# The last stage of an eight-core transformer layer: three attention pairs beside the output work, ordered by a planned clock

### What does this kernel compute?

```python
x = x + attn_a(layernorm(x))      # 16 heads share one 1024-wide score here
x = x + ffn(layernorm(x))
x = x + attn_b(layernorm(x))      # 16 heads of 64, causal
x = x + ffn(layernorm(x))

def attn_b(x):                    # x is (4096, 1024) on a core
    q, k, v = x @ Wq, x @ Wk, x @ Wv               # per head
    y = x + concat_heads(softmax(causal(q @ k.T / 8)) @ v) @ Wo
    return (y - mean(y)) * rsqrt(var(y) + 1e-3) * gamma + beta

def ffn(x):
    s = x @ Win + bin                              # 64 wide
    g = (relu(s[..., None] * W1 + b1) * W2).sum(-1) + b2   # 16 inner terms
    return g @ Wout + bout
```

### What was edited?

The head stage takes five pairs instead of six, with the projections of all pairs still in it; K, Q and V become rings of four, and the projections' weights and squares share memory with what the last stage uses. The last stage holds pairs 5, 6 and 7, its query blocks in the order 0, 2, 3, 1, 6, 5, 7, 4. Its plan comes from a model of the engines' clocks: four lanes (output projection, its norm, the FFN's first part, the FFN's inner and second part) and the transposes of finished units offer their next piece, and the piece that could start first by the model is queued. The rsqrt on ScalarE is a piece apart from the statistics. The multiplication by gamma, the sum with the residual and the FFN's hidden terms run on GpSimd; the residual tiles are a ring of eight, and ScalarE's share of the last FFN's transposed tiles goes to VectorE.

```diff
 NP = 8
-UNITS = ([(p, i) for p in range(6) for i in range(NQ2)]
-         + [(p, i) for i in range(NQ2) for p in (6, 7)])
+HEAD = 5
+NR = 4
+ORDER = [0, 2, 3, 1, 6, 5, 7, 4]
+UNITS = ([(p, i) for p in range(HEAD) for i in range(NQ2)]
+         + [(p, i) for i in ORDER for p in range(HEAD, NP)])
+UNIT = {u: x for x, u in enumerate(UNITS)}
...
+class Stage:
+    PE = {"op": 0.22, "Ftr": 0.13,
+          "Fproj": 0.23, "Fstack": 0.45, "Fout": 0.25, "ctr": 0.25}
+    DVE = {"op": 0.75,
+           "ostat": 1.6, "onorm": 0.85, "Fstat": 3.1, "Faff": 0.85, "Ftr": 0.7, "Fproj": 0.45,
+           "Fmid": 0.5, "Fstack": 0.45, "Fout": 0.7, "ctr": 0.45, "bfin": 1.3}
+    ACT = {"orst": 0.6, "Frst": 0.6}
+    POOL = {"ostat": 2.4, "onorm": 4.8, "Fhid": 0.7}
+    LAG = {"cload": 5.0, "pload": 8.0}
+    HOP = 0.12
...
+    def start(self, it):
+        k = it[0]
+        t = self.ready(it)
+        if t is None:
+            return None
+        if k in self.PE:
+            if self.open is None:
+                t = max(t, self.bank[self.nbank % 2])
+            return max(t, self.pe)
+        if k in self.DVE:
+            return max(t, self.dve)
+        if k in self.ACT:
+            return max(t, self.act)
+        return max(t, self.pool if k in self.POOL else self.pe)
...
+    def fill(self, until, backlog):
+        while True:
+            best = None
+            for n, lane in enumerate(self.lanes):
+                if not lane:
+                    continue
+                it = lane[0][0]
+                k = it[0]
+                if self.open is lane:
+                    at = self.pe
+                elif self.open is not None and k in self.PE:
+                    continue
+                else:
+                    at = self.start(it[:-1] if k in SLICES else it)
+                if at is None or k in self.PE and at + 0.1 >= until or at >= until + 0.8:
+                    continue
+                if k in self.DVE and k not in self.PE and self.dve - self.pe > backlog:
+                    continue
+                if k in self.ACT and at > self.act + 0.05:
+                    continue
+                if best is None or (at, n) < best[0]:
+                    best = (at, n), lane
+            if best is None:
+                return
+            lane = best[1]
+            if lane[0][0][0] in SLICES:
+                self.open = lane
+            self.put(lane[0].pop(0))
+            if not lane[0]:
+                lane.pop(0)
+                if self.open is lane:
+                    self.open = None
...
+    def score(self, g, dur):
+        self.plan.append(("bS", g))
+        self.pe = max(self.pe, self.exp.get(g - 2, 0.0)) + 0.32
+        self.act = max(self.act, self.pe + 0.1) + dur
+        self.exp[g] = self.act
+    def value(self, g, cost, masked, after):
+        self.plan.append(("bAV", g))
+        t = self.exp[g] + (0.7 if masked else 0.1)
+        self.pe = max(self.pe, t, after) + cost
...
+def o_lanes():
+    ops, nrm, ffn, mid = [], [], [], []
+    for k in range(NQ2):
+        ops += [one(0.0, "cload", k), one(0.0, "pload", k, 0), one(0.0, "pload", k, 1)]
+        for t in range(4):
+            ops += [sliced(8, 0.22, "op", k, t, 0), sliced(8, 0.22, "op", k, t, 1),
+                    one(0.0, "ostat", k, t)]
+            if t % 2:
+                nrm += [one(0.0, "orst", k, t), one(0.0, "onorm", k, t - 1),
+                        one(0.0, "onorm", k, t)]
+    for u in range(2 * NQ2):
+        ffn += [one(0.0, "Fstat", "B", u), one(0.0, "Frst", "B", u),
+                one(0.0, "Faff", "B", u, 0), one(0.0, "Faff", "B", u, 1),
+                sliced(4, 0.13, "Ftr", "B", u, 0), sliced(4, 0.13, "Ftr", "B", u, 1),
+                sliced(4, 0.24, "Fproj", "B", u)]
+        for j in range(8):
+            mid += [one(0.0, "Fhid", "B", u, j)]
+            mid += [one(0.0, "Fmid", "B", u, j - 1)] if j else []
+        mid += [one(0.0, "Fmid", "B", u, 7)]
+        mid += [sliced(2, 0.45, "Fstack", "B", u)]
+        mid += [one(0.25, "Fout", "B", u, t, oh) for t in range(2) for oh in range(2)]
+        mid += [one(0.0, "Fstore", "B", u)]
+    return ops, nrm, ffn, mid
...
+    ops, nrm, ffn, mid = o_lanes()
+    st = Stage(plan, [[one(0.0, *z) for _, z in later], mid, ffn, nrm,
+                      ops])
+    ctrs = st.lanes[0]
+    for x in range(HEAD * NQ2):
+        st.done["bfin", x] = 0.0
+    for g in (half, half + 1):
+        st.act += cost[g]
+        st.exp[g] = st.act
+    fin = 0.0
+    for g in range(half, len(STEPS)):
+        x, p, i, kc, n, cnt = STEPS[g]
+        if g + 2 < len(STEPS):
+            st.score(g + 2, cost[g + 2])
+        av = 0.1 + 0.24 * (512 - first_query(g)) / 512.0
+        share = st.left() * cost[g] / sum(cost[g:])
+        st.fill(max(st.exp.get(g + 1, st.pe + 0.6) - av + 0.4, st.pe + share),
+                0.3 if n >= cnt - 2 else 1.5)
+        st.value(g, av, n < 4, fin if n == 0 else 0.0)
+        if n == cnt - 1:
+            st.put(("bfin", x))
+            fin = st.dve + 0.12
+            ctrs.append([("ctr", x)])
+    st.finish()
+    st.rest()
...
+        elif kind == "Fhid":
+            ph, u, j = a
+            b, use = tb.bank["Fproj", ph, u]
+            q.wait_ge(P.f_out[b], use)
+            q.wait_ge(P.d_g, 8 * (NQA + u) + j - 1)
+            q.on(e.tensor_scalar(M.ff[:, 1 + j % 2, :], M.ff[:, 0, :], M.w1p[:, j:j + 1],
+                                 M.nb1p[:, j:j + 1], ALU.mult, ALU.max)).then_inc(P.g_h, 1)
+        elif kind == "onorm":
+            m, t = a
+            xt, y = M.xt[:, 4 * (m % 2) + t, :], M.yt[:, t % 2, :]
+            q.wait_ge(P.d_yg, nth[it])
+            q.on(e.tensor_tensor(y, y, M.gamB, ALU.mult)).then_inc(P.g_yg, 1)
+            q.wait_ge(P.g_xb, nth["ostat", m, t])
+            q.wait_ge(P.g_yg, nth[it])
+            q.on(e.tensor_tensor(xt, xt, y, ALU.add)).then_inc(P.g_x3, 1)
...
+        elif kind == "Fmid" and a[0] == "B":
+            ph, u, j = a
+            n = 8 * (NQA + u) + j
+            if j == 0:
+                b, use = tb.bank["Fstack", *((ph, u - 1) if u else ("A", NQA - 1))]
+                q.wait_ge(P.f_mm[b], use)
+            q.wait_ge(P.d_g, n - 1)
+            q.wait_ge(P.g_h, nth["Fhid", ph, u, j])
+            hb, gb = M.ff[:, 1 + j % 2, :], M.ff[:, 3 + j % 2, :]
+            if j < 2:
+                q.on(e.tensor_scalar(gb, hb, M.w2p[:, j:j + 1], None, ALU.mult)
+                     ).then_inc(P.d_g, 1)
+            else:
+                q.on(e.scalar_tensor_tensor(gb, hb, M.w2p[:, j:j + 1], gb, ALU.mult, ALU.add)
+                     ).then_inc(P.d_g, 1)
...
         elif kind == "onorm":
             m, t = a
             y = M.yt[:, t % 2, :]
-            q.wait_ge(P.gb_in, 32)
-            q.wait_ge(P.a_rstd, tb.rstd["ostat", m, t | 1])
-            q.on(e.scalar_tensor_tensor(y, y, M.mv[:, 0, t % 2, 0:1], M.gamB, ALU.subtract,
-                                        ALU.mult)).then_inc(P.d_yg, 1)
-            q.wait_ge(P.g_xb, nth["ostat", m, t])
-            q.wait_ge(P.d_yg, nth[it])
-            q.on(e.scalar_tensor_tensor(M.xt[:, t, :], y, M.rst[:, 0, 0, t % 2:t % 2 + 1],
-                                        M.xt[:, t, :], ALU.mult, ALU.add)).then_inc(P.d_x3, 1)
+            q.wait_ge(P.a_rstd, tb.rstd["orst", m, t | 1])
+            q.on(e.tensor_scalar(y, y, M.mv[:, 0, t % 2, 0:1], M.rst[:, 0, 0, t % 2:t % 2 + 1],
+                                 ALU.subtract, ALU.mult)).then_inc(P.d_yg, 1)
...
+        elif kind in ("orst", "Frst"):
+            u = 0 if kind == "orst" else 1
+            q.wait_ge(P.d_mv, group["ostat" if kind == "orst" else "Fstat", *a])
+            rstd(u, M.epsa if u else M.epsb)
+            rs += 1
+            rstd2(u, rs).then_inc(P.a_rstd, 1)
...
+        M.K = alloc(sb, "K", [128, NR, S], BF16)
+        M.Q = alloc(sb, "Q", [128, NR, S], BF16)
+        M.VB = alloc(sb, "VB", [128, NR, 32, 2, 66], BF16)
...
+        M.lntB = alloc(sb, "lntB", [128, 2, DM], BF16)
+        M.bt_in = M.K[:, NR - 1, :].rearrange("p (a b) -> p a b", a=4)
...
         with ExitStack() as sp:
             M.BT = alloc(sp, "BT", [128, 8, S], BF16)
+            M.wr = alloc(sp, "wrB", [128, 2, 3, 8, 128], BF16)
+            M.sqB = alloc(sp, "sqB", [128, 4, 512], BF16)
...
+            M.xt = alloc(so, "xtB", [128, 8, DM], F32)
```

More of the change, by code:

```diff
@@ L197, in first_query, with k_pieces @@
     return 128 * j if 0 <= j else 0
-def plan_b(plan):
[L201 to L212, removed]
+def k_pieces(which, p):
+    out = []
+    for n in range(NQ2):
+        out.append(sliced(8, 0.22, "kq", which, p, n))
+        if n % 4 == 3:
+            out.append(one(0.4, "bnorm", which, p, n // 4))
+    return out
@@ new lines, in proj_pieces, with __init__, needs, ready @@
+def proj_pieces(p):
+    v = [sliced(4, 0.46, "bv", p, b) for b in range(8)]
+    out = k_pieces("k", p) + k_pieces("q", p) + v[:1] + [one(0.1, "bound", p)] + v[1:3]
```

(195 more changed lines are left out.)

43 lines of the change are left out of this document (15 added, 28 removed).

### Where does the old version spend its time?

How to read it: one execution, slowest core, us unless ns; L and a number is a source line. 1 busy time by engine, 2 the same in 40 slices (tenths; PEclk the granted TensorE clock), 3 DMA queues, 4 the chain that set the end, 5 groups by cost and what they waited for, 6 DMA issues and landing times.

```text
span 2920.6 us, 54157 instructions; the slowest of 8 cores (2898.0 to 2920.6 us)
## 1 busy us (share of the span) xinstructions
PE 2330.1 (80%) x21482; PEld 1385.9 (47%) x21482; DVE 1310.2 (45%) x2729; ACT 1479.3 (51%) x1933; POOL 209.8 (7%) x360
## 2 busy tenths in 40 slices
PE   5787889899999747899999989899875766676664
PEld 2354555566666424555545454545452323333331
DVE  3266566555554443222222222222215555555667
ACT  2232222222222212788888888888864545454440
POOL 0000000000000000100000000101001111011110
PEclk9998999999999868999999999999987767776775
DMA  8043424111111123000000000000021021202121
GB/s 266 29 97 106 102 69 112 52 66 52 51 51 37 37 89 92 20 7 20 7 20 11 14 22 5 22 7 9 7 81 62 35 76 46 75 33 75 46 75 58
DMA packets 62293, 156.08 MB, mean 53 GB/s; under 512 B 7969, under 2 KB 24353, under 8 KB 61538
## 3 DMA queue, kind: packets, MB, share of 16 engines
q1 hardware_dynamic: 59184, 143.68, 14.7%
q0 software_dynamic: 1024, 8.39, 2.1%
q10 hardware_dynamic: 1842, 0.54, 0.1%
HBM read 110.64 MB, written 58.72 MB: 58 GB/s over the span
## 4 chain that ended last, share of the span: by engine, by line
PE 64%; DVE 18%; ACT 7%; DMA 5%; issue 5%; ACTq 0%; SPq 0%; DVEq 0%
PE SB L871 11%; PE F L820 9%; PE AVB L889 9%; PE AV L769 7%; PE SA L750 6%; PE F L848 5%; PE F L860 4%; ACT attB L1401 4%; DVE bnst L937 3%; PE F L726 3%; DVE ff L1091 2%; DMA CTX<-c_scr 2%; PE F L712 2%; PE F L670 2%; PE F L800 2%
## 5 line engine op out<-in xcount | busy, mean ns | idle before, releaser
L1401 ACT ACTIVATE attB<-SB,negCB 128x1024 bf16<-128x1024 f32 (+3 forms) x1152 | 1133.8, 1046 | 338.3 <-PE SB L871 333.0
L871 PE MATMUL SB<-Q,K 64*128 64x512 bf16 (+3 forms) x2304 | 453.3, 389 | 67.9 <-ACT attB L1401 65.9
L889 PEld LDWEIGHTS AVB<-VB,attB 128*128 128x128 bf16 x8448 | 401.6, 101 | 222.3 <-issue 107.3
L889 PE MATMUL AVB<-VB,attB 128*128 128x65 bf16 x8448 | 475.0, 199 | 7.2 <-DVE ctxn L1207 6.2
L820 PE MATMUL F<-BT,wrB 128*128 128x512 bf16 x1024 | 299.3, 383 | 8.0 <-DVE K L1148 4.3
L1360 ACT ACTIVATE attA<-SA,cst 128x256 bf16<-128x256 f32 x272 | 124.7, 467 | 343.7 <-PE SA L750 339.8
L769 PE MATMUL AV<-Va,attA 128*128 128x512 bf16 x1056 | 285.9, 397 | 0.0
L750 PE MATMUL SA<-qbA,XT 128*128 128x256 bf16 (+1 forms) x2176 | 275.6, 271 | 4.9 <-ACT attA L1360 4.9
L860 PE MATMUL F<-woB,CTX 128*128 128x512 bf16 x512 | 174.5, 463 | 107.2 <-DMA CTX<-c_scr 89.7
L1041 DVE TENSOR_TENSOR asum<-asum,attA 128x256 f32<-128x256 f32 (+1 forms) x256 | 106.7, 417 | 329.2 <-ACT attA L1360 326.2
L750 PEld LDWEIGHTS SA<-qbA,XT 128*128 128x128 bf16 x2176 | 210.3, 99 | 84.0 <-issue 11.3
(11 more groups left out here) (143 smaller groups left out, 2357.3 us busy)
## 6 DMA issues: line engine op xcount, KB each, us to landing
xp<-x SPq DMA_DIRECT2D x64, 512.0 KB, 5.9
xs<-xp SPq DMA_DIRECT2D x32, 512.0 KB, 3.4
xtB<-xs SPq DMA_DIRECT2D x32, 512.0 KB, 4.9
out<-xtB SPq DMA_DIRECT2D x32, 512.0 KB, 3.6
b_scr<-lntA SPq DMA_DIRECT2D x32, 256.0 KB, 2.6
lntB<-b_scr SPq DMA_DIRECT2D x32, 256.0 KB, 3.8
c_scr<-ctxT SPq DMA_DIRECT2D x64, 128.0 KB, 1.8
CTX<-c_scr SPq DMA_DIRECT2D x8, 1024.0 KB, 7.8
```

Source lines behind the costliest of these rows:

```text
L871: mm = e.matmul(M.SB[g % 2][:, h, qo:512], M.K[64 * h:64 * h + 64, p % 3, kc * 128:(kc + 1) * 128], M.Q[64 * h:64 * h + 64, p % 3, q0 + qo ...
L889: mm = e.matmul(M.AVB[:, h, 66 * t:66 * t + 65], M.attB[:, g % 3, h, t * 128:(t + 1) * 128], M.VB[:, p % 3, kc, h, 0:65], start=(n == 0 an ...
L1401: q.on(e.activation(M.attB[:, g % 3, :, qo:512], M.SB[g % 2][:, :, qo:512], AF.Exp, bias=M.negCB[:, 8 * p + i:8 * p + i + 1])).then_inc(P. ...
```

### How long did it take before?

| what | us |
|---|---|
| time, median of 3 | 2918.99 (2917.2 to 3112.71) |
| profiled execution, its time | 2922.1 |
| span of its slowest core | 2920.6 |
| TensorE busy | 2330.1 (80%) |
| ScalarE busy | 1479.3 (51%) |
| VectorE busy | 1310.2 (45%) |
| GpSimd busy | 209.8 (7%) |
| last stage begins | about 2,150 |
| last exponential begins | 2818.98 |

### What happened to the run time?

New time over old: 0.934, so faster.

The changed kernel takes 2728.68 us (median of 4 runs, 2726.74 to 2730.2) against 2923.41 us: a ratio of 0.934, 95% interval 0.9316 to 0.9364. The span of the profiled core is 2725.2 us.

A forecast was written before the change was run, and what follows sets the result against it. TensorE was taken to bound the head stage, no engine the last. Start at 2,033 us plus 740 us (665 for TensorE's work, some 50 for the end, about 25 for masks) gave 2,773; predicted 2,775 us, range 2,705 to 2,865.

The forecast's parts named there:

- the main mechanism: Last stage: the planned order, the longer transfer lead and the extra pair keep TensorE as full as in the head stage.
- the 0.9 assumed: Last stage: TensorE's assumed busy share, as in the head stage, turning 600 us of work into 665 us.
- The earlier start of the last stage: Head stage: 144 steps leave at 0.81 us each, so the last stage begins 117 us earlier, near 2,033 us.
- TensorE's work in the stage: Last stage: attention steps and other work together keep TensorE busy 590 to 600 us.
- The attention steps: Last stage: 432 steps take 350 us of TensorE and 425 us of ScalarE.
- The rest: Last stage: TensorE's work other than attention steps, 124 us per 400, some 240 us over 770 us.
- 25 us for masks: Last stage: masks queue behind GpSimd's long passes and add about 25 us.
- The end after the last exponential: End of the kernel: the output chain after the last attention adds some 50 us.
- the one on GpSimd: Last stage: GpSimd stays below 590 to 600 us, with 230 us of passes and perhaps 90 us; VectorE loses that work.
- the forecast's 90 us: Last stage: the FFN's inner part adds perhaps 90 us on GpSimd, an estimate from its width.

### Why was the prediction right?

It forecast 2,775 us, and 2,728.7 us were measured: the direction and the main mechanism held, and several terms were off in ways that partly cancelled, so that the closeness of the number is in part luck.

- **The main cause is the planned order of the last stage.** With the old spreading by cost shares put back alone, the changed kernel takes 3018.53 us instead of 2728.68, so the order is worth 290 us. It is worth 258 us with the elementwise work on VectorE in both (2943.14 to 2685.52 us), and 272 us with two pairs in the last stage in both (3029.41 to 2757.12 us). The forecast took it that the order, the longer lead of the loads and the third pair would keep TensorE as full as in the head stage. TensorE's busy share in the last stage rose from 0.67 to 0.81 (474.4 of 583 us), not to the 0.9 assumed.

- **How the old order lost the time** is seen in the timeline of the kernel before around 2,440 us (start, us, engine, line, operation):

```profile
2438.03 1.28 DVE L1116 TENSOR_TENSOR xtB<-F,xtB 128x512 f32<-128x512 f32 x2
...
2439.38 0.81 SPq L490 DMA_DIRECT2D out<-xtB  x2
2440.39 0.63 SPq L543 DMA_DIRECT2D CTX<-c_scr  x1
...
2448.34 0.58 PE L860 MATMUL F<-woB,CTX 128*128 128x512 bf16 x1 [12.01 <-DMA CTX<-c_scr]
...
2449.62 0.47 ACT L1401 ACTIVATE attB<-SB,negCB 128x256 bf16<-128x256 f32 x1 [4.34 <-PE SB L871]
...
2450.39 0.61 PE L871 MATMUL SB<-Q,K 64*128 64x512 bf16 x2
...
2454.24 0.61 PE L871 MATMUL SB<-Q,K 64*128 64x512 bf16 x2
...
2456.18 0.39 PE L871 MATMUL SB<-Q,K 64*128 64x512 bf16 x2
```

The first output matmul of a block stood in TensorE's queue before its input was there. TensorE idled 12.01 us with attention steps queued behind it, and ScalarE ran dry with it. The load was under way for the last 8 us of that; its issue had come 4 us into the wait, right behind a store that waited for a sum on VectorE. The clock costs more time on top. By the busy times of the same stretch (columns as in the earlier trace rows, the clock third from the end) it stood at the lower of its two levels, 0.50, from shortly before this wait until after it:

```profile
2428.00:2432.00 4.00, 2.03 (x16) 0.80 (x16) 3.11 (x10) 1.18 (x2) 1.17 (x2) 1.00 0.00 0
...
2433.00:2456.00 23.00, 9.65 (x58) 4.07 (x59) 11.90 (x19) 5.70 (x9) 2.60 (x2) 0.50 0.43 144
2457.00:2460.00 3.00, 2.63 (x28) 1.32 (x26) 2.19 (x3) 2.17 (x3) 0.00 (x0) 1.00 0.00 0
```

It had fallen at about 2,432 us, after 4 us in which TensorE was busy 2.03 us and waited for the FFN in between, and was back at 1.00 by 2,457 us. A pair of score matmuls took 0.61 us at 0.50 and 0.39 us after. The mean clock over the stage was 0.73, and 0.90 with the planned order. What the clock gives by itself was not separated. But the same 21,482 matmuls kept TensorE busy 2330.1 us before and 2263.2 us now: of the 195 us by which the span fell, 67 are shorter busy time and 128 are idle time that is gone.

- **The load is the smaller part.** With the plan's lead for these loads set to nothing, the kernel took about 26 us more, a difference that its wide interval does not settle, and TensorE's wait for the context went from 2.2 to 24.8 us. The rest of the order's 258 to 290 us is, by the traces, spread over many dependent hops between engines: under the old order with the work on VectorE, TensorE waited 65.6 us of 400 for the FFN's sums, and 4.3 us of 548 with the planned order. These hops were read from the traces and not taken away one by one. The new order of the query blocks and the ring of eight were not tried alone either. The runs with the old order have both, and the best of them takes 2943.14 us, so with the third pair and the separate rsqrt they are together no gain without the plan; whether the plan needs them stays open.

- **The earlier start of the last stage** was forecast as 117 us and measured as 114 us. But it is no gain of that size, since the steps have to be paid later: with six pairs in the head and two in the last stage, the planned kernel takes 2757.12 us, so the third pair is worth 28 us, and about 11 us under the old order.

- **TensorE's work in the stage was mis-sized:** 590 to 600 us were forecast, and it was busy 474.4 + 45.9 = 520 us from 2,044 us to the end. The attention steps cost what was forecast, 172.0 us in scores and 180.4 us in values against 350. The rest was 168 us and not 240. The forecast had taken it from stretches at a clock of 0.72 to 0.75, with 0.81 us for each step there. In the kernel before, a step of that stage cost 265.6/288 = 0.92 us, and the rest was 220 us. Too much work was divided by too high a share: 600/0.9 = 665 us, with 25 us for masks, made 690 us for the stage up to the last exponential, which took 583.

- **The end after the last exponential** was taken as 50 us and took 98 us, from 2,627 to 2,725 us. No row stood behind the 50: in the kernel before, 101.6 us lay between the start of the last exponential (2818.98 us) and the end of the span (2920.6 us), and the change left that nearly as it was. With GpSimd's new work back on VectorE the end still took 92 us, although GpSimd stands in it, as the chain that ended last shows from 2,640 us on (start, us, what):

```profile
2641.61 5.59 POOL ff L818 x4
2647.20 4.63 POOL xtB L812 x2
...
2652.46 2.84 POOL ytB L824
2655.38 2.34 POOL xtB L827
...
2691.24 6.81 POOL ff L818 x5
...
2706.62 7.03 POOL ff L818 x5
```

So the sum came out near by errors that partly cancelled: the stage was 107 us shorter than forecast, the end 48 us longer, and the stage began 11 us later, which leaves 48 us between the forecast of 2,773 us and the span of 2,725 us.

- **The step that failed is the one on GpSimd:** its new work (gamma, the residual sum and the FFN's hidden terms) was said to stay below TensorE, to relieve VectorE, and to cost some 25 us through masks that queue behind it. It did stay below (442 us busy from 2,044 us on, against TensorE's 520), but that did not make it free. With that work, and the plan's prices for it, back on VectorE the kernel takes 2685.52 us, so it costs 43 us under the planned order, and 75 us under the old one. The masks alone kept TensorE waiting 36.4 us, and no wait for a mask shows with the work on VectorE. The hidden terms took 1,365 ns each on GpSimd; the forecast's 90 us for 128 of them, an estimate, and the plan's own price of 0.7 us, were half of that. Part of the 43 us may therefore be a plan made with a wrong price; a plan with the measured one was not tried. VectorE had the room: with all of the work back it was busy 397.5 of 553 us.

### What carries over to other kernels?

Where engines walk their queues in order, the place of a piece in the queue can be worth more than the engine that it runs on, here 258 to 290 us against 43 to 75: queue it when the model says that its inputs are there, and keep the work that never waits ahead of it. Before moving work to a less busy engine, look at what else stands in that engine's queue; a short mask that TensorE needs must not stand behind 2.4 us passes. A gain in an earlier stage that only moves work later is to be priced at both ends: 144 steps cost 100 us in one stage and 70 us in the other.

### What did the runs show of the hardware?

GpSimd's passes with two inputs slow VectorE directly. In the changed kernel, this pass on GpSimd (timeline of GpSimd, then of VectorE):

```profile
2474.31 2.35 POOL L812 TENSOR_TENSOR xtB<-xtB,betB 128x1024 f32<-128x1024 f32 x1
```

```profile
2474.69 2.25 DVE L1294 SCALAR_TENSOR_TENSOR ff<-ff,cst 128x256 f32<-128x256 f32 x1
...
2480.92 0.48 DVE L1294 SCALAR_TENSOR_TENSOR ff<-ff,cst 128x256 f32<-128x256 f32 x1 [1.12 <-POOL ff L818]
```

An instruction of 0.48 us on VectorE took 2.25 us and ended with GpSimd's at 2,476.7 to 2,476.9 us. Of the 96 instructions of this kind in the last stage, 15 ran beside a two-input pass on GpSimd, and 11 of these took over 1 us; 65 ran beside hidden terms alone, which read one tensor, and none of these took over 0.78 us. By the Trainium skill, "SBUF — State Buffer", section "Who interferes with whom", a VectorE instruction with two inputs in SBUF contends with a GpSimd instruction that reads SBUF, and the port pair that they share is an exclusive lock. The trace agrees for the passes with two inputs, by its 2.25 us against 0.48, and does not show it on VectorE for the hidden terms.

A pass of 1,024 elements with two inputs took 2,374 to 2,444 ns on GpSimd and 1,277 ns on VectorE (with the gamma product there), a factor of 1.9. The Trainium skill, "GPSIMD Engine Reference", section "4.1 Engine selection", says about 2 for two inputs, and the trace agrees; it calls one input roughly line-rate, and here the hidden term of 256 elements, one tensor and two per-partition scalars, took a median of 1,252 ns against 409 ns on VectorE, a factor of 3.1, so that the measurement decides against it for this size.
